# Ranking edges by bin: two bins counted in one fp16 column, one rank instruction for four tiles, and fixed places in a zero-filled row table

## The chip, the cores and the metric

The kernel runs on one core of one Trainium2 chip. The metric is the device time of one launch in microseconds, the median of several runs. The profile is of one execution on that core. In names of engines, PE is TensorE, PEld its weight load, DVE is VectorE, ACT is ScalarE, POOL is GpSimd and SP is SyncE, which here issues most of the transfers.

## The reference

There are 50,000 nodes with 128 channels and 50,000 edges (src, dst); the edges come sorted by dst. Two graph layers are applied, each behind a layer norm and a ReLU.

```python
h = relu(layernorm(x))
ef = ssp(gaussians(edge_weight) @ Wf1 + bf1) @ Wf2 + bf2
agg = segment_sum((h @ W_lin.T)[src] * ef, dst, 50000)
x = x + ssp(agg @ Wm1 + bm1) @ Wm2 + bm2
h = relu(layernorm(x))
neigh = h[dst] @ W_neigh.T + b_neigh
out = x + h @ W_self.T + b_self + segment_sum(neigh, src, 50000) / max(count(src), 1)
```

So the first sum goes by dst, in which the edges are sorted, and the second by src, in which they are not. Rows of `neigh` therefore have to be brought into the order of src before they can be summed.

## The kernel before, in words

Rows and edges are padded to 50,176, which are 392 tiles of 128 and 98 quads of four tiles. A bin is 256 nodes, so there are 196 bins (`BINS`), two to a quad. The program has three parts, one after the other, with all engines meeting between them.

**Setup** (lines 346 to 586) finds for each edge its place in a table of rows ordered by bin. Each edge of a tile lies on its own partition; `onehot` holds for each of the 392 tiles a row of 196 numbers, one where the bin of the edge is. It is made in 14 chunks of 28 tiles, ten on DVE by one comparison each (`bin_onehots`, L410) and four on ACT (L573 and L576). PE counts the bins of each pair of tiles as the chunks come (L529). DVE takes the counts (L457 and after), PE sums them over pairs (L534 to L539), and DVE makes `base`, the first free place of each bin for each pair of tiles (L467 to L471). Then come the ranks: for each of 196 pairs PE adds the edges of the same bin ahead of each edge in its tile (L546, a triangular matrix whose diagonal is a large mark) to the bin's base (L547), 392 columns to a PSUM bank, and the place is read out of it: on DVE as the maximum of each row (L474, 140 pairs), on ACT as a sum behind a ReLU that removes the rest (L585, 56 pairs). Between the last one-hot and the counts DVE also does the checks of the windows (L425 to L454); their result `starts` is stored by SP (L370) and loaded again as one row (L372). POOL gathers the keys of some tiles (L498) and splits the biases (L503 to L515). SP issues all loads first, and then fills the pad rows at the end of three tables (L365 to L368).

**The main part** (to line 1207) is a loop over 98 quads that is skewed by hand: each engine's `step` gives the stages of up to 18 quads in a fixed order. The last of them writes each edge's row of `neigh`, with a one and the edge's src behind it (130 numbers), into `row_table` at its place, by four indirect transfers of POOL to a quad (`scatter`, L814).

**The last part** (from line 1208) is a loop over 98 quads. SP reads the first places of the quad's two bins from `bin_row` and loads 320 rows (`BCAP`) from each into one half of the partitions (L1246 to L1249). DVE compares the rows' src with the nodes (L1273, L1276), PE sums by 40 matmuls (L1304), ACT divides by the count (L1320), POOL adds (L1339), and ACT's queue stores the result.

Of the kernel before, what the change touches and what calls it, by code (L numbers as in the profile page):

```python
# [9 lines left out]
P = 128  # L10
QT = 4
QROWS = QT * P
QUADS = -(-N_ROWS // QROWS)
ROWS = QUADS * QROWS
# [12 lines left out]
DVE_BANKS, ACT_BANKS = (0, 1, 4, 5), (2, 3, 6, 7)  # L27
# [8 lines left out]
PAIRS = TILES // 2  # L36
GROUP = 64
GROUPS = -(-PAIRS // GROUP)
ACT_PAIRS = PAIRS // 7 * 2
DVE_PAIRS = PAIRS - ACT_PAIRS  # L40
CHUNKS = 14
ACT_CHUNKS = (3, 6, 9, 13)
MARK = 65536.0
# [112 lines left out]
def gnn_kernel(nc, ins, out_dram):  # L156
    f32, i32, bf16 = mybir.dt.float32, mybir.dt.int32, mybir.dt.bfloat16
# [4 lines left out]
    with ExitStack() as ctx:  # L162
# [13 lines left out]
        row_dram = dram("row_table", [ROWS + BCAP, RW])  # L176
# [28 lines left out]
        weights_loaded = sem("weights_loaded")  # L205

        pads = sb("pads", [P, 3 * RW])
# [25 lines left out]
        bin_row = sb("bin_row", [1, BINS], i32)  # L233
        pos = sb("pos", [P, TILES], i32)
        reach = sb("reach", [P, TILES // 2, WT])
# [44 lines left out]
        with ExitStack() as sems:  # L280
# [33 lines left out]
            neg_bin = sems.enter_context(nc.sbuf_tensor("neg_bin", [P, TILES], f32))  # L314
            apart = sems.enter_context(nc.sbuf_tensor("apart", [P, TILES // CHUNKS, BINS], bf16))
            violations = sems.enter_context(nc.sbuf_tensor("violations", [P, 6], f32))
            violated = sems.enter_context(nc.sbuf_tensor("violated", [P, 1], f32))
            part = sems.enter_context(nc.sbuf_tensor("part", [P, 12, C], f32))
            partb = sems.enter_context(nc.sbuf_tensor("partb", [P, 12, C], bf16))
            bins = sems.enter_context(nc.sbuf_tensor("bins", [P, TILES], i32))  # L320
            binf = sems.enter_context(nc.sbuf_tensor("binf", [P, TILES], f32))
            onehot = sems.enter_context(nc.sbuf_tensor("onehot", [P, PAIRS, 2 * BINS], mybir.dt.float8e4))
            tri_b = sems.enter_context(nc.sbuf_tensor("tri_b", [P, P], bf16))
            ends2_b = sems.enter_context(nc.sbuf_tensor("ends2_b", [P, 2 * P], bf16))
            prefix_b = sems.enter_context(nc.sbuf_tensor("prefix_b", [P, P], bf16))
            select = sems.enter_context(nc.sbuf_tensor("select", [P, GROUP, P], bf16))
            pair_counts = sems.enter_context(nc.sbuf_tensor("pair_counts", [P, GROUPS, 2, BINS], f32))
            pair_sums = sems.enter_context(nc.sbuf_tensor("pair_sums", [P, GROUPS, BINS], bf16))
            total = sems.enter_context(nc.sbuf_tensor("total", [P, BINS], f32))
            running = sems.enter_context(nc.sbuf_tensor("running", [P, BINS], f32))  # L330
            bin_start = sems.enter_context(nc.sbuf_tensor("bin_start", [P, BINS], f32))
            over = sems.enter_context(nc.sbuf_tensor("over", [P, BINS], f32))
            base = sems.enter_context(nc.sbuf_tensor("base", [P, GROUPS, 2, BINS], i32))
            base_parts = sems.enter_context(nc.sbuf_tensor("base_parts", [P, GROUPS, 2, BINS], i32))
            base_b = sems.enter_context(nc.sbuf_tensor("base_b", [P, GROUPS, 2, BINS], bf16))
            posf = sems.enter_context(nc.sbuf_tensor("posf", [P, TILES], f32))
            onehots, select_ready, pairs_counted = s0("onehots"), s0("select_ready"), s0("pairs_counted")
# [11 lines left out]
            def _(sp):  # L349
# [24 lines left out]
                sp.wait_ge(pads_set, 16 * 4)  # L374
# [3 lines left out]
            def _(dve):  # L378
# [10 lines left out]
                link(nc.vector.memset(violations[:], 0.0))  # L389
                dve.wait_ge(dst_loaded, 16 * 5)  # L390
# [13 lines left out]
                link(nc.vector.tensor_scalar(bins[:], src_nat[:], 8, None, ALU.logical_shift_right))  # L404
                link(nc.vector.tensor_copy(binf[:], bins[:]))
                nc.vector.tensor_scalar(neg_bin[:], binf[:], -1.0, None, ALU.mult).then_inc(neg_ready, 1)
# [6 lines left out]
                bin_onehots(0)  # L413
                dve.wait_ge(weights_loaded, 16 * (len(weights) + len(rows)))

                nc.vector.tensor_copy(ends2_b[:], ends2[:])
# [1785 lines left out]
```

## Time and profile before

| what | value |
|---|---|
| median of 3 runs | 1727.57 us (1727.44 to 1730.19) |
| the profiled execution's own time | 1730.19 us |
| its span | 1730.2 us |
| setup, to the last instruction of DVE | 0 to 167.7 us |
| main part | 168 to 1440 us |
| last part | 1440 to 1730 us |
| busy over the span | PE 1550.4, DVE 1414.7, ACT 1137.0, POOL 1085.9 us |

An engine's busy time is a sum over the span; what a change in one part is worth has to be read in that part. A row of the timeline gives the start, the time to the end of the group, the engine, line and operation, what is written and read with partitions times elements, how many instructions the row merges, and in brackets how long the engine was idle before it and for what. Instructions of one engine overlap a little: the distance between starts is what each one costs.

### The profile page before, as it was taken

The page shows a single profiled execution, that of the slowest core. Times are in us where ns is not written, and L with a number is a line of the kernel's source. Part 1 is how long each engine was busy: PE and PEld are TensorE (multiplying, and loading weights), DVE is VectorE, ACT ScalarE, POOL GpSimd, SP SyncE. Part 2 cuts the span into 40 slices and gives each one's busy share as a digit, 9 for nine tenths or more (in the row PEclk, how much of TensorE's full clock was granted, in tenths as well). Part 3 has the DMA queues.
Part 4 walks back from the last instruction along what each step waited for, and adds up shares of the span by engine and source line. Part 5 has one row for each costly group of instructions (what it writes and reads, how often), then busy time and mean ns, then how long its engine had stood idle before and what let it go on. Part 6 is the DMA issues. An engine that isn't in the chain of part 4 may idle for free. (4 is left out here: it accounts for less than half of the span.)

```text
span 1730.2 us, 52569 instructions
## 1 busy us (share of the span) xinstructions
PE 1550.4 (90%) x14618; PEld 1214.4 (70%) x14618; DVE 1414.7 (82%) x4723; ACT 1137.0 (66%) x2695; POOL 1085.9 (63%) x943
## 2 busy tenths in 40 slices
PE   3688689999999999999999999999999845998996
PEld 1344457777777777777777777777777744888886
DVE  8998468988888898888898888888988724788886
ACT  6957677877877777777777777777774311344443
POOL 6930543477666666666676677776763463677776
PEclk9889689999999999999999999999999967999999
DMA  3000255777777777777777776777766545899997
GB/s 94 0 1 9 72 138 156 201 219 225 211 227 214 220 225 212 223 217 220 224 216 224 216 205 198 206 202 199 210 188 191 146 142 163 250 281 272 272 280 210
DMA packets 281446, 327.75 MB, mean 189 GB/s; under 512 B 42556, under 2 KB 208958, under 8 KB 281348
## 3 DMA queue, kind: packets, MB, share of 16 engines
q1 hardware_dynamic: 204356, 248.84, 49.6%
q0 software_dynamic: 25248, 52.08, 10.9%
q10 hardware_dynamic: 51744, 25.70, 5.2%
q8 instruction: 40, 0.66, 0.2%
q14 instruction: 58, 0.48, 0.1%
HBM read 206.74 MB, written 119.72 MB: 189 GB/s over the span
## 5 line engine op out<-in xcount | busy, mean ns | idle before, releaser
L803 POOL DMA_INDIRECT xg<-in_x,srcs x392 | 414.3, 1057 | 354.9 <-issue 238.1
L814 POOL DMA_INDIRECT row_table<-row_out,posq x392 | 387.7, 989 | 169.2 <-issue 114.7
L1304 PE MATMUL psum<-bin_rows,bin_hot 64*128 64x129 f32 x3920 | 249.9, 281 | 47.7 <-DVE bin_hot L1276 46.6
L1304 PEld LDWEIGHTS psum<-bin_rows,bin_hot 64*128 64x128 f32 x3920 | 232.2, 192 | 65.5 <-DVE bin_hot L1276 50.9
L1146 PE MATMUL psum<-hwin,hotT 64*128 64x128 f32 x2352 | 165.3, 289 | 16.4 <-DMA hwin<-h_table 13.5
L1146 PEld LDWEIGHTS psum<-hwin,hotT 64*128 64x128 f32 x2352 | 147.1, 196 | 29.7 <-issue 17.5
L1046 ACT ACTIVATE xn<-xg,shift,rstd 128x128 f32<-128x128 f32 x392 | 161.0, 493 | 0.8 <-DVE shift L868 0.6
L1134 PE MATMUL psum<-hot,win 64*128 64x128 f32 x2352 | 159.2, 282 | 1.2 <-DVE hot L898 1.2
L1276 DVE TENSOR_TENSOR bin_hot<-iota,bin_rel 128x1280 f32<-128x1280 f32 x98 | 148.3, 1514 | 4.3
L1134 PEld LDWEIGHTS psum<-hot,win 64*128 64x128 f32 x2352 | 140.3, 189 | 13.4 <-DVE hot L898 1.5
L1112 PEld LDWEIGHTS psum<-wneigh,nhT 128*128 128x128 f32 x784 | 96.1, 192 | 70.3 <-issue 70.0
L1052 ACT ACTIVATE nhT<-psum 128x512 f32<-128x512 f32 x98 | 58.6, 598 | 125.1 <-PE psum L1118 118.7
L1125 PE MATMUL psum<-basis,wf 50*128 50x512 f32 x196 | 114.3, 664 | 24.6 <-DVE su L875 18.2
L1320 ACT ACTIVATE x<-psum,inverse 128x128 f32<-128x128 f32 x200 | 57.2, 369 | 105.1 <-DVE inverse L1286 105.1
L1023 ACT ACTIVATE nclamp<-psum,cols 128x512 f32<-128x512 f32 x98 | 67.3, 687 | 79.6 <-PE psum L1168 79.6
L1112 PE MATMUL psum<-wf,su 128*128 128x128 f32 x784 | 118.5, 296 | 0.0
L1112 PEld LDWEIGHTS psum<-wf,su 128*128 128x128 f32 x784 | 99.3, 199 | 23.3 <-issue 23.3
L1112 PE MATMUL psum<-wm,nsu 128*128 128x128 f32 x784 | 113.8, 288 | 0.0
L1112 PE MATMUL psum<-wneigh,nhT 128*128 128x128 f32 x784 | 113.3, 288 | 0.0
L1168 PE MATMUL psum<-aggs,wm 128*128 128x512 f32 x196 | 109.6, 641 | 2.5 <-ACT aggs L1052 2.5
L1112 PEld LDWEIGHTS psum<-wm,nsu 128*128 128x128 f32 x784 | 95.1, 191 | 22.4 <-issue 22.4
L906 DVE TENSOR_SCALAR comb<-x,nmv,nsmall 128x128 f32<-128x128 f32 x392 | 110.0, 357 | 0.1
(167 smaller groups left out, 3572.8 us busy)
## 6 DMA issues: line engine op xcount, KB each, us to landing
win<-msg_table SPq DMA_DIRECT2D x392, 96.8 KB
hwin<-h_table SPq DMA_DIRECT2D x392, 96.0 KB
bin_rows<-row_table SPq DMA_DIRECT2D x196, 162.5 KB, 3.6
msg_table<-msgw SPq DMA_DIRECT2D x98, 258.0 KB
nx<-in_x_nodes SPq DMA_DIRECT2D x98, 256.0 KB
h_table<-h1s SPq DMA_DIRECT2D x98, 256.0 KB
y_table<-ys SPq DMA_DIRECT2D x61, 256.0 KB
out<-xg ACTq DMA_DIRECT2D x50, 256.0 KB, 4.1
```

The source lines that it names most:

```text
L803: nc.gpsimd.indirect_dma_start(out=xg[:, par, t, :], out_offset=None, in_=ins["x"], in_offset=bass.IndirectOffsetOnAxis(ap=srcs[:, par, t: ...
L814: nc.gpsimd.indirect_dma_start(out=row_dram, out_offset=bass.IndirectOffsetOnAxis(ap=posq[:, par, t:t + 1], axis=0), in_=row_out[:, par, t ...
L906: last = nc.vector.tensor_scalar(nxn[:, t, :], x1[:, par, t, :], nmv[:, t, 0:1], nrstd[:, t:t + 1], ALU.subtract, ALU.mult)
L1023: nc.scalar.activation(c, ups, ACT.Relu, bias=high, scale=-1.0).then_inc(done, 1)
L1046: last = nc.scalar.activation(out[:, t, :], source[:, t, :], ACT.Relu, bias=shift_[:, t:t + 1], scale=rstd_[:, t:t + 1])
L1112: last = nc.tensor.matmul(ps[:, t * P:(t + 1) * P], left[:, t * P:(t + 1) * P], weights_[:], start=(b is None), stop=(b is None or t == QT ...
L1125: nc.tensor.matmul(u_ps[:], wf1[at:at + BASIS, :], basis[at:at + BASIS, slot, :], start=True, stop=True).then_inc(e_u, 1)
L1134: last = nc.tensor.matmul(tile_ps(agg_at, 2 * g + h), win[half_of(h), par, g, w, 0:C], hot[half_of(h), par, g, w, :], start=(w == 0), stop ...
L1146: last = nc.tensor.matmul(tile_ps(rows_at, 2 * g + h), hotT[half_of(h), par, g, w, :], hwin[half_of(h), par, g, w, :], start=(w == 0), sto ...
L1168: nc.tensor.matmul(nu_ps[:], wm1[:], aggs[:], start=True, stop=True).then_inc(n_u, 1)
L1276: nc.vector.tensor_tensor(bin_hot[:, par, :, :], iota4[:, 0:BIN].unsqueeze(1).broadcast_to([P, BT, BIN]), bin_rel[:].unsqueeze(2).broadcas ...
L1304: last = nc.tensor.matmul(bank[2 * slot + b][:, h * MW:(h + 1) * MW], bin_hot[half_at(b), slot % 2, w, h * P:(h + 1) * P], bin_rows[half_a ...
```

## The change

- A bin's count is no longer a column of its own. Column k of 98 stands for the quad k; an edge of its lower bin adds 1 there and one of its upper bin 1/1024. The one-hots are fp16 and half as wide (98), and are made by one `tensor_scalar` for each tile, with two scalars that differ by partition (the column and the number), eleven chunks on DVE and three on ACT.
- With 98 columns a tile, four tiles fill the 392 columns: 98 count matmuls for 196, and 98 rank units for 196, 84 read by DVE and 14 by ACT. Sums over units are made in f32.
- Each bin has its 320 rows at a fixed place in the table, so `bin_start`, `bin_row` and the prefix over bins are gone. The table has 62,720 rows, and seven transfers of SP fill it with zeros in setup, from one run of 364 zeros read again and again (1,456 bytes each). The first scatter waits for them.
- In the last part SP issues one load of 128 partitions for a quad in place of two register reads and two loads of 64.
- The checks of the windows on DVE move from ahead of the counts to behind the base.
- The two counts are taken apart again, and the bin's place added, by twelve operations of DVE on 392 columns at step 4 of the main part (`decode_positions`).

```diff
-ACT_PAIRS = PAIRS // 7 * 2
-ACT_CHUNKS = (3, 6, 9, 13)
+ZERO_DMAS = 7
+ZERO_RUN = 364
+ACT_UNITS = QUADS // 7
+ACT_CHUNKS = (3, 7, 11)
+FIELD = 1024.0
...
-                sp.dma_start(row_dram[ROWS:ROWS + 3 * HALF_P, :].rearrange("(p w) c -> p (w c)", p=HALF_P), pads[0:HALF_P, 0:3 * RW]).then_inc(pads_set, 16)
-                sp.dma_start(row_dram[ROWS + 3 * HALF_P:ROWS + BCAP, :].rearrange("(p w) c -> p (w c)", p=HALF_P), pads[0:HALF_P, 0:2 * RW]).then_inc(pads_set, 16)
...
+                for k in range(ZERO_DMAS):
+                    sp.dma_start(row_dram.rearrange("r c -> (r c)").rearrange("(k p r n) -> k p r n", k=ZERO_DMAS, p=P, n=ZERO_RUN)[k, :, :, :],
+                                 pads[:, 0:ZERO_RUN].unsqueeze(1).to_broadcast([P, ZERO_RUNS, ZERO_RUN])).then_inc(table_zeroed, 16)
                 sp.wait_ge(starts_ready, 1)
                 sp.dma_start(off_dram.rearrange("(p g) -> p g", g=QT), starts[:, 0:QT]).then_inc(starts_out, 16)
...
-                def bin_onehots(k):
+                def packed_onehots(k):
                     per = TILES // CHUNKS
-                    nc.vector.tensor_tensor(onehot[:].rearrange("p r (h b) -> p (r h) b", h=2)[:, k * per:(k + 1) * per, :],
-                                            iota4[:, 0:BINS].unsqueeze(1).broadcast_to([P, per, BINS]),
-                                            binf[:, k * per:(k + 1) * per].unsqueeze(2).broadcast_to([P, per, BINS]), ALU.is_equal, saturate=False).then_inc(onehots, 1)
+                    for t in range(k * per, (k + 1) * per):
+                        last = nc.vector.tensor_scalar(onehot[:, t, :], iota_h[:], columnf[:, t:t + 1], packed_one[:, t:t + 1], ALU.is_equal, ALU.mult)
+                    last.then_inc(onehots, 1)
...
-                for r in range(DVE_PAIRS):
+                def take_ranks(r):
                     dve.wait_ge(ranked, r + 1)
...
+                for r in range(DVE_UNITS):
+                    take_ranks(r)
...
-                for n in range(PAIRS):
-                    if n % 7 in (2, 5):
+                for n in range(QUADS):
+                    if n % 7 == 3:
...
+                        if at_first(q, 1):
+                            pool.wait_ge(table_zeroed, 16 * ZERO_DMAS)
...
+                        count, upper, scaled = spare_rows
+                        link(nc.vector.tensor_scalar(scaled, half_bit[:], UNMARK + MARK - 0.34375, None, ALU.subtract))
+                        link(nc.vector.tensor_tensor(count_int, scaled, posf[:], ALU.add))
...
+                        link(nc.vector.tensor_tensor(pos[:], count, slot0[:], ALU.add))
...
-                        for b, start in enumerate(row_values(bin_row, 2 * q, 2, ROWS)):
-                            sp.dma_start(bin_rows[half_at(b), slot, :, :].rearrange("p w c -> p (w c)"),
-                                         row_dram[bass.ds(start, BCAP), :].rearrange("(p w) c -> p (w c)", p=HALF_P)).then_inc(rows_loaded[slot], 16)
+                        sp.dma_start(bin_rows[:, slot, :, :].rearrange("p w c -> p (w c)"),
+                                     row_dram.rearrange("(q p w) c -> q p (w c)", p=P, w=BT)[q, :, :]).then_inc(rows_loaded[slot], 16)
```

How instructions stand in setup on DVE before, from the first one-hot to the checks:

```order
L406 TENSOR_SCALAR neg_bin<-binf 128x392
L410 TENSOR_TENSOR onehot<-iota,binf 128x5488
L416 CAST ends_b<-ends 128x256
L417 CAST prefix_b<-prefix 128x128
L418 CAST tri_b<-tri 128x128
L410 TENSOR_TENSOR onehot<-iota,binf 128x5488 x9
L425 CAST tile_keysf<-tile_keys 98x640
```

and in the changed kernel:

```order
L429 SCALAR_TENSOR_TENSOR neg_key<-columnf,consts,neg_key 128x392
L434 TENSOR_SCALAR onehot<-iota_h,columnf,packed_one 128x98 x28
L439 CAST ends_h<-ends 128x256
L440 CAST tri_h<-tri 128x128
L434 TENSOR_SCALAR onehot<-iota_h,columnf,packed_one 128x98 x280
L446 COPY unit_counts<-psum 128x784
L447 TENSOR_TENSOR half_sums<-unit_counts 128x392
L448 TENSOR_TENSOR unit_sums<-half_sums 128x196
```

Ten long comparisons have become 308 short ones, and the counts come directly behind them.

On SP, the end of setup's queue before:

```order
L365 DMA row_table<-pads 64x390
L366 DMA row_table<-pads 64x260
L367 DMA msg_table<-pads 64x387
L368 DMA h_table<-pads 64x384
L370 DMA block_starts<-starts 98x4
L372 DMA start_row<-block_starts 1x392
```

and in the changed kernel:

```order
L379 DMA msg_table<-pads 64x387
L380 DMA h_table<-pads 64x384
L382 DMA row_table<-pads 3200x1x364 x7
L385 DMA block_starts<-starts 98x4
L387 DMA start_row<-block_starts 1x392
```

The seven fills stand ahead of the two small transfers that setup ends with on SP.

## Rows read from the trace of the kernel before

**Rows 1.** Windows: stretch, busy (instructions) of PE, PEld, DVE, ACT, POOL; clock, DMA share, GB/s

```profile
98.00:168.00 70.00, 67.88 (x393) 37.00 (x391) 67.51 (x144) 51.60 (x224) 5.42 (x12) 0.97 0.00 1
168.00:1440.00 1272.00, 1186.51 (x10094) 921.90 (x10094) 1033.86 (x4117) 906.12 (x1961) 802.02 (x784) 0.96 0.68 196
1440.00:1730.00 290.00, 249.86 (x3920) 232.21 (x3920) 225.77 (x392) 112.06 (x392) 198.87 (x98) 0.96 0.89 257
```

**Rows 2.** Timeline of DVE, from the first one-hots to the bases

```profile
14.96 0.36 DVE L406 TENSOR_SCALAR neg_bin<-binf 128x392 f32<-128x392 f32 x1
15.24 5.87 DVE L410 TENSOR_TENSOR onehot<-iota,binf 128x5488 fp8e4<-128x5488 f32 x1
...
21.50 52.78 DVE L410 TENSOR_TENSOR onehot<-iota,binf 128x5488 fp8e4<-128x5488 f32 x9
74.20 0.74 DVE L425 CAST tile_keysf<-tile_keys 98x640 f32<-98x640 int32 x1
...
85.98 1.79 DVE L457 COPY pair_counts<-psum 128x1568 f32<-128x1568 f32 x1
...
96.17 1.11 DVE L471 CAST base_b<-base_parts 128x1568 bf16<-128x1568 int32 x1
```

**Rows 3.** Timeline of DVE, ranks and the end of setup

```profile
102.13 64.65 DVE L474 TENSOR_REDUCE posf<-psum 128x2 f32<-128x392 f32 x136 [0.74 <-PE psum L547]
...
167.59 0.15 DVE L484 CAST flag<-psum 1x1 int32<-1x1 f32 x1 [0.28 <-PE psum L561]
```

**Rows 4.** Timeline of PE, first ranks

```profile
98.29 0.53 PE L547 MATMUL psum<-base_b,select 128*128 128x392 bf16 x1
98.62 0.53 PE L546 MATMUL psum<-onehot,tri_b 128*128 128x392 fp8e4 x1
```

**Rows 5.** Timeline of ACT, its one-hots and one rank

```profile
16.72 9.87 ACT L573 ACTIVATE apart<-iota,neg_bin 128x196 bf16<-128x196 f32 x28
...
104.82 0.39 ACT L585 ACTIVATE psum<-psum,cols 128x196 f32<-128x196 f32 x1
```

**Rows 6.** Timeline of DVE in the main part, operations with one and two scalars by partition

```profile
1213.04 0.22 DVE L892 TENSOR_SCALAR rel<-win,qhalf 128x6 f32<-128x6 f32 x1
1213.18 1.11 DVE L906 TENSOR_SCALAR comb<-x,nmv,nsmall 128x128 f32<-128x128 f32 x4
1214.20 0.21 DVE L868 SCALAR_TENSOR_TENSOR shift<-emv,cols,rstd 128x4 f32<-128x4 f32 x1
```

**Rows 7.** Timelines of POOL (setup, then last part) and of DVE beside it

```profile
56.86 5.82 POOL L506 CAST partb<-part 128x128 bf16<-128x128 f32 x1
...
103.74 0.61 POOL L515 CAST bias<-part 128x512 bf16<-128x512 f32 x1
...
1607.86 2.02 POOL L1339 TENSOR_TENSOR comb<-nx,y_kept 128x512 f32<-128x512 f32 x1 [0.66 <-ACT nx L1320]
...
1604.22 0.23 DVE L1273 TENSOR_SCALAR bin_rel<-bin_rows,qbin 128x5 f32<-128x5 f32 x1 [0.53 <-issue]
...
1609.26 0.65 DVE L1273 TENSOR_SCALAR bin_rel<-bin_rows,qbin 128x5 f32<-128x5 f32 x1
```

**Rows 8.** Timeline of SP's queue at the end of setup

```profile
18.11 0.60 SPq L368 DMA_DIRECT2D h_table<-pads  x1
...
77.60 0.35 SPq L370 DMA_DIRECT2D block_starts<-starts  x1
79.91 0.22 SPq L372 DMA_DIRECT2D start_row<-block_starts  x1
```

**Rows 9.** Windows: a stretch of the last part, columns as in rows 1

```profile
1540.00:1580.00 40.00, 36.20 (x582) 33.34 (x578) 33.08 (x57) 16.08 (x57) 30.43 (x15) 1.00 0.97 280
```

**Rows 10.** Timeline of DVE in the main part's ramp, where step 4 begins

```profile
206.39 0.38 DVE L842 BATCH_NORM_AGGREGATE emv<-stats 128x2 f32<-128x6 f32 x4
209.22 0.69 DVE L886 TENSOR_TENSOR msgw<-psum,efb 128x512 f32<-128x512 f32 x1 [2.45 <-PE psum L1112]
```

**Rows 11.** The chain of waits, 1440 to the end: shares of it by engine and line

```profile
by line: PE psum L1304 20.7%; DMA bin_rows<-row_table 18.8%; SPq L1248 14.6%; SPq L250 12.2%; issue 12.2%; DVE bin_hot L1276 8.8%; SPq L1258 3.9%; DVE bin_rel L1273 2.7%; POOLq L1206 0.4%; POOL xg L1339 0.4%; DVE caps L1283 0.4%; SPq L85 0.
```

More of the change, by code:

```diff
@@ L232, in gnn_kernel @@
         flag = sb("flag", [1, 1], i32)
-        bin_row = sb("bin_row", [1, BINS], i32)
         pos = sb("pos", [P, TILES], i32)
+        posf = sb("posf", [P, TILES])
+        half_bit = sb("half_bit", [P, TILES])
+        slot0 = sb("slot0", [P, TILES])
         reach = sb("reach", [P, TILES // 2, WT])
@@ L323, in gnn_kernel @@
[L323 to L334, printed above, removed]
@@ new lines, in gnn_kernel @@
+            total = sems.enter_context(nc.sbuf_tensor("total", [P, QUADS], f32))
+            both = sems.enter_context(nc.sbuf_tensor("both", [P, QUADS], i32))
+            upper = sems.enter_context(nc.sbuf_tensor("upper", [P, QUADS], f32))
+            lower_n = sems.enter_context(nc.sbuf_tensor("lower_n", [P, QUADS], f32))
+            over = sems.enter_context(nc.sbuf_tensor("over", [P, 3, QUADS], f32))
+            base = sems.enter_context(nc.sbuf_tensor("base", [P, GROUPS, QT, QUADS], f32))
@@ L408, in bin_onehots @@
-                def bin_onehots(k):
+                nc.vector.tensor_scalar(slot0[:], binf[:], float(BCAP), None, ALU.mult)
+                link(nc.vector.scalar_tensor_tensor(out=half_bit[:], in0=columnf[:], scalar=minus_two, in1=binf[:], op0=ALU.mult, op1=ALU.add))
+                link(nc.vector.tensor_scalar(packed_one[:], half_bit[:], -1.0 / FIELD, 1.0, ALU.mult, ALU.add))
+                link(nc.vector.tensor_scalar(neg_key[:], half_bit[:], -1.0 / 32.0, None, ALU.mult))
+                nc.vector.scalar_tensor_tensor(out=neg_key[:], in0=columnf[:], scalar=minus_two, in1=neg_key[:], op0=ALU.mult, op1=ALU.add).then_inc(neg_ready, 1)
@@ new lines, in _ @@
+                dve.wait_ge(prefix_ready, 1)
+                link(nc.vector.tensor_copy(base[:, :, 0, :], psum[:, 4:4 + GROUPS, 0:QUADS]))
+                for t in range(QT - 1):
+                    link(nc.vector.tensor_tensor(base[:, :, t + 1, :], base[:, :, t, :], unit_counts[:, :, t, :], ALU.add))
+                link(nc.vector.tensor_scalar(base_int[:], base[:], FIELD, None, ALU.mult))
+                nc.vector.tensor_scalar(base_parts[0:GROUP], base_int[0:GROUP], 10, None, ALU.logical_shift_right)
@@ new lines, in _ @@
+                link(nc.vector.tensor_scalar(base_parts[GROUP:P], base_int[GROUP:P], 1023, None, ALU.bitwise_and))
+                nc.vector.tensor_copy(base_h[:], base_parts[:]).then_inc(base_ready, 1)
+                link(nc.vector.tensor_copy(total[:], bank[1][:, 0:QUADS]))
+                nc.vector.tensor_scalar(over[:, 0, :], total[:], float(2 * BCAP) + 0.4, None, ALU.is_gt)
+                link(nc.vector.tensor_scalar(both[:], total[:], 0.34375, None, ALU.add))
+                link(nc.vector.tensor_tensor(upper[:], both[:], total[:], ALU.subtract))
@@ L423, in _ @@
+                link(nc.vector.tensor_scalar(upper[:], upper[:], FIELD, None, ALU.mult))
+                link(nc.vector.tensor_tensor(lower_n[:], both[:], upper[:], ALU.subtract))
+                nc.vector.tensor_scalar(over[:, 1, :], upper[:], float(BCAP), None, ALU.is_gt)
+                link(nc.vector.tensor_scalar(over[:, 2, :], lower_n[:], float(BCAP), None, ALU.is_gt))
+                link(nc.vector.tensor_reduce(out=violations[:, 5:8], in_=over[:], axis=AX.X, op=ALU.add))
                 dve.wait_ge(tiles_in, 16 * (QT + 1))
```

175 lines of the change are left out of this document (100 added, 75 removed).

## The prediction

> **What bounds the kernel now.** I read the program by its parts first [rows 1]. Setup, 0 to 168 us, uses almost no DMA. In its rank stage, 98 to 168, PE is busy 67.88 and DVE 67.51 of 70 us. The main part, 168 to 1440 us, is 93% PE. The last part, 1440 to 1730, has DMA share 0.89, and 0.97 with 280 GB/s once it runs [rows 9]. The change works in setup, puts one piece of work into the ramp of the main part, and takes work of SP's out of the last part. Main loop and last loop keep their arithmetic and their bytes.
>
> Within setup I followed DVE, which is never idle for long: one-hots to 74.20, checks to 85.98, counts and bases to 97.28 [rows 2], ranks from 98.2 to 166.8, the flag at 167.6 [rows 3]. So setup is a chain on DVE, and each term below is a piece of it. The sum is made against the profiled execution, 1730.19 us, which is the highest of the three runs, 2.6 us above the median of 1727.57; the difference goes to the median.
>
> **The change, part by part.**
>
> *Preparing the keys.* DVE has seven more short operations (columns, two casts, `slot0`, `half_bit`, `packed_one`, a second step for `neg_key`) of at most 392 columns. One with an immediate costs 15.24 - 14.96 = 0.28 us [rows 2], one that waits for the one before some 0.4, and the two with three operands some 0.55 (392 columns at about one a cycle of DVE). One-hots start at 17.9, **+2.7**.
>
> *One-hots on DVE.* Before: ten comparisons, 5.87 + 52.78 = 58.65 us [rows 2]. Now 11 x 28 = 308 instructions with two scalars by partition. The nearest row is L906, an f32 instruction with two such scalars on 128 columns: four take 1214.20 - 1213.18 = 1.02, so 0.255 each [rows 6]. An instruction on 392 columns with an immediate costs 0.28 [rows 2]; were the columns all, 128 would cost 0.09 of it. So L906 is mostly fixed cost: if it does two columns a cycle, as the 0.28 implies for L406, 0.19 is fixed. L892, one such scalar on 6 columns, costs 1213.18 - 1213.04 = 0.14 [rows 6], half way, which fits a price for each scalar. 98 fp16 columns add 0.026 to 0.10, for 0.215 to 0.29; the low end falls to 0.15 if L906 did one column a cycle, its fixed cost then being 0.12. To this comes POOL, below. I take 0.24: 308 x 0.24 = 73.9, **+15.3**. Halving the width buys nothing here, since the count of instructions rules.
>
> *POOL beside them.* While DVE ran its long comparisons, an operation of POOL took 5.82 us instead of some 0.6 [rows 7]: it waited for the comparison to end. The last part shows the other direction: `bin_rel` takes 0.65 beside an addition of POOL and ends with it (1609.26 + 0.65 against 1607.86 + 2.02), and 0.23 otherwise [rows 7]. POOL has 52 bias operations in setup, which now fall between short instructions. At 5.42 / 12 = 0.45 us each [rows 1] they are 23 us of work; I count about 8 of it as lost to DVE, the step from 0.215 to 0.24. The Trainium skill ("SBUF — State Buffer", "SBUF: two separate sides") has DVE's two-port modes and POOL share one pair of ports, "an **exclusive lock**, not a bandwidth split"; by it DVE would lose up to all of POOL's time, which is the costly rival below.
>
> *ACT's chunks.* ACT gives three chunks for four; 28 squares took 9.87 at 196 columns [rows 5] and can't take more at 98. They end before 55 us, under DVE's; their cover is DVE's 74 us.
>
> *Last counts.* PE's counting of the last chunk was hidden under the checks. Now DVE waits for it: seven matmuls at 98.62 - 98.29 = 0.33 (the slow clock [rows 4], since PE idles between chunks) and the hand-over, **+2.7**.
>
> *Counts and bases.* Before: 98.21 - 85.98 = 12.2 [rows 2, 3]. Now half the columns: copy 0.95, two sums 0.9, five small f32 matmuls on PE 2.1, base and three additions 1.6, the parts and the cast 2.4, and 2.7 for nine operations on totals behind it: 10.7, **-1.5**. The f32 matmuls are priced at four passes of 98 columns; if they cost one pass, 1.2 less.
>
> *Checks moved.* 85.98 - 74.20 = 11.8 both ways [rows 2]. In their new place they delay DVE's first rank while PE waits on its four banks. No gain, no loss. The gathers of the tile keys, which POOL issues early, have till about 105 us.
>
> *Ranks.* One maximum costs 64.65 / 136 = 0.475 us [rows 3] whether it gives two numbers or four, as it reads 392 columns. 84 for 140: 39.9 for 68.6, first wait included, **-28.7**. PE has seven units (14 matmuls, 2.3 us at the rate of 393 in 67.88 us [rows 1]) in the time DVE takes six (2.85), and ACT four readings of less than 0.59 each (0.39 [rows 5] and the read of the sum); DVE sets the pace.
>
> *End of setup.* Two casts fewer, **-0.3**. Setup ends at 167.6 + 2.7 + 15.3 + 2.7 - 1.5 - 28.7 - 0.3 = 157.8, **9.8 us sooner**.
>
> *The fill.* 62,720 rows of 520 bytes are 32.6 MB. Behind L368's issue it starts at 18.7 [rows 8]. At 280 GB/s [rows 9] it takes 117 us, to 135; if the two small transfers must wait for it, SP ends 4.6 later (2.31 from one issue to the next [rows 8], twice), at 140, under DVE's 157.8. The cover is 18 us; it is gone when the fill runs below 32.6 / (157.8 - 4.6 - 18.7) = 243 GB/s. The rows give 196 [rows 1] to 280 [rows 9]; I take 280, because this is the only stretch that presses DMA, and here nothing reads. The first scatter comes 18 quads later and won't wait.
>
> *Decoding.* Twelve operations of 392 columns, most waiting for the one before, at 0.3 to 0.6: 6.3 us on DVE between 206.8 and 209.2, where it was idle 2.45 [rows 10]. 3.9 come through; half the ramp's steps wait for gathers already issued. I take **+3**, between 0 and 6.
>
> *Last part.* The chain gives SPq L1248 14.6% and L250 12.2% of 290 us [rows 11], 78 us, which one load in place of two and no register reads would cut by more than half. But the bytes are the same and DMA is at 0.97 [rows 9]; a load issued sooner waits longer. The first load and the first few quads, before the queue is full, can gain. Bounds 0 and 8; I take **-3**.
>
> Sum: -9.8 + 3 - 3 = -9.8: 1720.4 for the profiled execution, 1717.8 at the median. **Forecast 1718.**
>
> **Rivals.**
>
> *A. Cheap one-hots.* If the scalars cost nothing like this (0.15), 308 x 0.09 = 28 us more is saved: 1690. For it: L906 can be read so. Against it: L892 with 6 columns already costs 0.14.
>
> *B. Costly one-hots.* POOL's 23 us come fully out of DVE (66.2 + 23 = 89.7 with rounding), or each instruction costs 0.29: +15.8, 1734, slower than before. It decides from 0.272 us an instruction on. For it: `bin_rel`. The page's lock above is this rival. Against it: L906 runs beside POOL's gathers at a steady 0.255.
>
> *C. The fill bounds setup.* `block_starts` waits behind 32.6 MB in SP's queue. At 196 GB/s [rows 1] it ends at 185, SP at 190, 22 us later than setup ended before: 1727.6 + 22.4 + 3 - 3 = 1750, slower. It loses to before from 32.6 / (167.6 - 4.6 - 18.7) = 226 GB/s down. For it: no row shows a pure store of this size. Against it: 280 GB/s while reading and writing. The Trainium skill ("DMA: Bandwidth & Descriptors", "Queues, rings and completion order") says that descriptors of one ring are consumed in ring order; no run here shows it, and without that rule this rival has no mechanism.
>
> *D. PE stays at the slow clock in the ranks.* It is then busy less than before. 14 matmuls at 0.33 are 4.6 us for seven units: 64.7 for 39.9, 1743. Against it: the granted clock was 0.97 in that stage [rows 1], and PE is still busy 80% of it.
>
> *E. The change does nothing.* If the instruction that reads four numbers took twice as long, ranks would be the same length or longer. The row reads the same 392 columns, so hardly.
>
> **How the numbers follow.** About 0.2% (3.5 us) is what a measurement of this kernel can tell from no change. The forecast holds 0.53 (1710 to 1728 with the bounds of its terms; 0.45 of it faster, 0.08 the same). A 0.12, faster. B 0.18, of which 0.13 slower and 0.05 the same. C 0.10 and D with E 0.07: 0.01 faster, 0.04 the same, 0.12 slower. That makes faster 0.58, same 0.17, slower 0.25. The range reaches over most of A and B and the near half of C: 1692 to 1741.
>
> **What would show it.** Right: one-hots of DVE of 0.22 to 0.26 us, ending near 92; `starts` near 110; ranks 40 us long at 0.475 each; the fill landed before 140; DVE's flag near 158; the last part's steady interval unchanged. Wrong: `start_row` issued later than 150 (C), one-hots ending before 75 (A) or after 100 (B), a clock of 0.5 between 120 and 155 (D), or a last part shorter by over 8 us, which would mean that DMA at 0.97 was not its bound.

## The result, and the profile after

The changed kernel takes 1779.08 us (median of 4 runs, 1777.61 to 1782.83) against 1727.65 for the kernel before beside it: ratio 1.0298, 95% interval 1.028 to 1.0315. That is 51 us slower where 10 us faster was forecast, and above the stated range, which ended at 1741. The profiled execution spans 1776.0 us against 1730.2. One of the seven runs of the experiment `k_at230` (2178 us, granted clock 0.65) is a slow one and is left out of its ratio.

The windows of the changed kernel, by the parts and with the columns of [rows 1], and one stretch of the main loop:

```profile
98.00:168.00 70.00, 44.81 (x200) 16.83 (x200) 58.44 (x148) 23.95 (x119) 7.40 (x8) 0.77 0.34 105
168.00:1440.00 1272.00, 1184.65 (x9885) 921.69 (x9887) 1024.31 (x4083) 897.06 (x1946) 767.07 (x744) 0.96 0.66 190
1440.00:1776.00 336.00, 269.44 (x4131) 248.60 (x4129) 252.43 (x423) 117.47 (x401) 238.51 (x132) 0.92 0.83 242
...
400.00:1000.00 600.00, 549.41 (x4556) 432.00 (x4558) 466.18 (x1861) 408.02 (x885) 369.56 (x356) 0.94 0.67 196
```

The kernel before in that last stretch:

```profile
400.00:1000.00 600.00, 589.81 (x5152) 459.40 (x5154) 524.51 (x2101) 460.86 (x1002) 409.78 (x403) 1.00 0.76 219
```

In the same 600 us PE does 4556 matmuls instead of 5152, and every other engine is some 10% less busy, although the main loop's code is the same. So the loss is there. Setup and last part gained more than was forecast. DVE's timeline of the setup, to be laid beside [rows 2, 3]:

```profile
17.98 6.99 DVE L434 TENSOR_SCALAR onehot<-iota_h,columnf,packed_one 128x98 f16<-128x98 f16 x28
...
25.19 64.42 DVE L434 TENSOR_SCALAR onehot<-iota_h,columnf,packed_one 128x98 f16<-128x98 f16 x280
...
92.17 0.97 DVE L446 COPY unit_counts<-psum 128x784 f32<-128x784 f32 x1 [2.56 <-PE psum L560]
...
102.89 0.49 DVE L470 CAST tile_keysf<-tile_keys 98x640 f32<-98x640 int32 x1
...
118.70 35.64 DVE L503 TENSOR_REDUCE posf<-psum 128x4 f32<-128x392 f32 x75 [0.74 <-PE psum L577]
...
155.07 0.15 DVE L512 CAST flag<-psum 1x1 int32<-1x1 f32 x1 [0.28 <-PE psum L591]
```

The flag comes at 155.07 against 167.59 [rows 3]: 12.5 us sooner. SP's queue, to be laid beside [rows 8], and a window inside the fill:

```profile
17.71 79.90 SPq L382 DMA_DIRECT2D row_table<-pads  x7
105.74 5.12 SPq L385 DMA_DIRECT2D block_starts<-starts  x1
120.60 0.22 SPq L387 DMA_DIRECT2D start_row<-block_starts  x1
```

```profile
20.00:100.00 80.00, 33.10 (x108) 14.20 (x108) 74.65 (x312) 36.87 (x87) 25.39 (x53) 0.73 1.06 341
```

The fill runs at 341 GB/s. From `block_starts` to `start_row` it is now 120.60 - 105.74 = 14.9 us against 2.31 [rows 8]: the small transfer waits for the large ones ahead of it in its queue, but the second one is issued 34 us before DVE's flag ends the setup.

Where the main loop loses its time is seen at the back edge of the first rolled loop, steps 20 to 71, 13 passes of four. DVE's first operation of a pass, then its group between 400 and 1000 us, after and before:

```profile
454.93 0.96 DVE L933 TENSOR_TENSOR hot<-iota,rel 128x768 f32<-128x768 f32 x1 [4.50 <-issue]
```

```profile
L933 DVE TENSOR_TENSOR hot<-iota,rel 128x768 f32<-128x768 f32 x45 | 42.4, 943 | 62.5 <-issue 62.5
```

```profile
L898 DVE TENSOR_TENSOR hot<-iota,rel 128x768 f32<-128x768 f32 x50 | 46.7, 934 | 2.9 <-issue 2.9
```

The idle time before it, 62.5 us in this stretch against 2.9, is "issue": DVE waits for nothing that the profile shows as work. The profile has it in another place, the transfers that carry instructions. The row of queue 14 (packets, MB, share) over the whole span, after and before:

```profile
q14 instruction: 117, 0.96, 0.2%
```

```profile
q14 instruction: 58, 0.48, 0.1%
```

The extra packets, 8 KB each, lie almost all in the loop. Queue 14 from 420 to 980 us in the changed kernel:

```profile
q14 instruction: 51, 0.42, 0.3%
```

The same window of the kernel before has no such row. 51 packets in 560 us are five to each pass of 53.9 us. Two of the five go out while DVE is idle ahead of the `hot` at 454.93. Queue 14 from 450.3 to 454.9 us:

```profile
q14 instruction: 2, 0.02, 0.9%
```

### The profile page after: what moved, and what is told of

Read it like the earlier page. It is cut to its first block and busy times, and to the rows that moved or that the text cites. A ratio compares the mean times of both kernels' runs of the same rounds, so it can differ in the third digit from the quotient of the medians.

```text
span 1776.0 us, 51603 instructions
## 1 busy us (share of the span) xinstructions
PE 1532.0 (86%) x14320; PEld 1201.3 (68%) x14320; DVE 1420.2 (80%) x4989; ACT 1077.2 (61%) x2554; POOL 1043.0 (59%) x943
## 3 DMA queue, kind: packets, MB, share of 16 engines
q0 software_dynamic: 25248, 52.08, 10.5%
## 5 line engine op out<-in xcount | busy, mean ns | idle before, releaser
L849 POOL DMA_INDIRECT row_table<-row_out,posq x392 | 394.7, 1007 | 166.4 <-issue 116.6
L1362 PEld LDWEIGHTS psum<-bin_rows,bin_hot 64*128 64x128 f32 x3920 | 228.2, 189 | 58.6 <-DVE bin_hot L1334 44.6
L933 DVE TENSOR_TENSOR hot<-iota,rel 128x768 f32<-128x768 f32 x98 | 91.8, 937 | 64.0 <-issue 64.0
L1161 PE MATMUL psum<-bias,ones 3*128 3x512 bf16 x294 | 82.4, 404 | 67.4 <-DVE h1s L961 64.6
L1111 ACT ACTIVATE aggs<-psum 128x512 f32<-128x512 f32 x98 | 57.9, 591 | 125.3 <-PE psum L1193 120.2
L1171 PE MATMUL psum<-wf,su 128*128 128x128 f32 x784 | 127.9, 312 | 0.0
L1171 PEld LDWEIGHTS psum<-wf,su 128*128 128x128 f32 x784 | 107.7, 213 | 25.4 <-issue 25.4
```

The lines of the kernel that those rows point to most:

```text
L849: nc.gpsimd.indirect_dma_start(out=row_dram, out_offset=bass.IndirectOffsetOnAxis(ap=posq[:, par, t:t + 1], axis=0), in_=row_out[:, par, t ...
L933: nc.vector.tensor_tensor(hot[:, par, :, :, :], by_half(iota4[:])[:, 0, :, :].unsqueeze(2).broadcast_to([P, 2, WT, P]), rel[:].unsqueeze(3 ...
L1111: nc.scalar.activation(out, ps, func).then_inc(done, 1)
L1161: nc.tensor.matmul(ps[:], ones3[at:at + 3, :], bias3[at:at + 3, b, :], start=True, stop=False)
L1171: last = nc.tensor.matmul(ps[:, t * P:(t + 1) * P], left[:, t * P:(t + 1) * P], weights_[:], start=(b is None), stop=(b is None or t == QT ...
L1362: last = nc.tensor.matmul(bank[2 * slot + b][:, h * MW:(h + 1) * MW], bin_hot[half_at(b), slot % 2, w, h * P:(h + 1) * P], bin_rows[half_a ...
```

## The experiments

The start of `su` (DVE) of a few quads, minus that of the same quad in the kernel before, in us, from the profiled executions (a pass is four quads; the first rolled loop is 20 to 71, the second 76 to 95), and the last `bin_hot`:

| quad | after | a_align | b_nop10 | a_nop32 | k_at230 | k_at236 |
|---|---|---|---|---|---|---|
| 0 | -12.8 | -13.0 | -0.5 | -13.3 | -11.8 | -12.3 |
| 16 | -11.3 | -9.4 | -0.4 | -10.8 | -8.1 | -8.7 |
| 20 | -11.3 | -9.4 | -0.4 | -10.5 | -2.5 | -2.6 |
| 24 | -2.5 | -4.9 | 5.1 | -9.9 | -2.6 | 4.3 |
| 48 | 30.9 | -7.2 | 40.3 | -11.4 | -3.5 | 40.3 |
| 68 | 60.7 | -6.7 | 71.9 | -12.8 | -2.5 | 67.6 |
| 76 | 58.7 | -8.9 | 70.0 | -14.5 | -3.7 | 65.6 |
| 92 | 59.2 | -8.5 | 69.9 | 16.3 | -3.8 | 66.0 |
| last bin_hot | 46.0 | -17.9 | 67.5 | 7.9 | -17.4 | 59.0 |

**Where the loop stands.** Theory I: the DVE body of the first rolled loop is 278 instructions (the trace has 278 records of DVE in a pass); if it touches three blocks of 256, it is fetched again in every pass. Nothing is to be seen of that in the loop's code. Rivals were the transfers (longer table, zeros, fixed places) and the decoding.

`a_nop64`, `a_nop32` (33 in place of 65) on the changed kernel, `b_nop10` (11) on the kernel before. In the traces DVE's first back edge comes 64, 32 and 10 records later, so one of the added instructions takes the place of another each time:

```diff
+                for _ in range(65):
+                    nc.vector.engine_nop()
                 dve.wait_ge(dst_loaded, 16 * 5)
```

> The changed kernel with idle instructions put on DVE while it waits for the keys at the start, so many that all that follows stands 64 places later in DVE's program; no work is changed. The body of the first rolled loop of the main part is 278 DVE instructions, waits and register moves counted, and stands 1205 instructions from DVE's start, against 939 in the kernel before; by remainders of 256 that is 181 against 171. Theory I (placement): the body no longer lies within two blocks of 256 instructions, so each of its 13 passes fetches it again and DVE waits about 5.4 us at the back edge. 64 further on (remainder 245 plus what the loader puts ahead, so past the block's end) it lies in two blocks again: 13 x 5.4 = 70 us come back, time 1709 us (1704 to 1716), no 8 KB instruction fetches between 400 and 980 us, PE granted about 1.00 there. Theory D (transfers: zero-filled, longer row table or fixed places slow the loop) and theory C (the decoding at step 4 and what it delays): nothing of that is touched, time stays 1779 us, up to 4 us more for the added instructions.

Measured: 1715.32 us, ratio 0.992 (0.9889 to 0.9951). By the ratios (1.0298 and 0.992) the idle instructions bring back 65 us. Queue 14 has one packet from 420 to 980 us.

> The changed kernel with fewer such instructions at the same place: everything stands 32 places later. Theory I: the first loop's body (remainder 181 + 32) has passed the block's end and lies in two blocks again, but the second loop's body (276 instructions, remainder 161 + 32 = 193 plus some 54 to 63 of the loader's, over 236) now does not: the 70 us of steps 20 to 72 come back and the 5 passes of steps 76 to 96 lose 5 x 5.4 = 27 us instead; time 1736 us (1728 to 1745), with 8 KB fetches only in about 1150 to 1400 us. Theories C and D: 1779 us, the loss where it was.

Measured: 1741.53 us, ratio 1.006 (1.004 to 1.0081). The table shows the loss where it was foretold: none over quads 20 to 76, where the lead even grows by 4 us, then from -14.5 at quad 76 to 16.3 at quad 92. Queue 14 from 1080 to 1240 us, where after and before have 6 and no packets:

```profile
q14 instruction: 15, 0.12, 0.2%
```

> The kernel before with so many idle instructions on DVE, while it waits for the keys, that all that follows stands 10 places later, nothing else. Theory I: remainder 171 + 10 = 181, as in the changed kernel, so the first loop's body crosses into a third block: +70 us, time 1797 us (1788 to 1803), five 8 KB fetches a pass from 400 us on. Theories C and D: 1728 us, no change.

Measured: 1798.96 us, ratio 1.0396 (1.0362 to 1.043). Ten places, filled with instructions that cost nothing to be seen (quads 0 to 20 in the table), make the kernel before 4% slower. Its stretch of the main loop is that of the changed kernel above:

```profile
400.00:1000.00 600.00, 550.88 (x4587) 431.87 (x4585) 466.69 (x1878) 409.22 (x890) 368.01 (x358) 0.94 0.68 197
```

`a_align`, DVE alone:

```diff
+    if align:
+        eng.addr_align(256, offset=32, max_nops=4)
     rounds(first, KEEP_AT, False)
```

> The changed kernel with a directive ahead of the first rolled loop on DVE that places the next instruction 32 places past a multiple of 256 whatever stands before it (the padding is branched over). The second loop then starts some 492 places on, remainder 12. Theory I: both bodies lie in two blocks, time 1709 us (1704 to 1716), as with 64 added. Theories C and D: 1779 us.

Measured: 1711.0 us, ratio 0.9891 (0.986 to 0.9921). The row of `hot` from 400 to 1000 us is back to that of the kernel before, and so is the stretch:

```profile
L935 DVE TENSOR_TENSOR hot<-iota,rel 128x768 f32<-128x768 f32 x51 | 47.6, 933 | 3.6 <-issue 3.6
```

```profile
400.00:1000.00 600.00, 590.94 (x5164) 460.64 (x5162) 526.27 (x2103) 460.49 (x1004) 403.92 (x402) 1.00 0.76 220
```

Fill, fixed places and decoding are all in this kernel, so they aren't the loss.

`k_at230` and `k_at236` are `a_align` with another offset.

> a_align with 230 in place of 32: the body of the first rolled loop on DVE (278 instructions) starts two instructions later, at place 232 past a multiple of 256, and ends at 510. The second loop's body falls at 212 (232 + 236 places past two multiples) and ends at 488. Theory I, exact form (a body runs without fetches when it touches two blocks of 256 instructions, and pays when it touches a third): fits, ratio to the kernel before 0.989 (0.986 to 0.992), as a_align. Theory T (the engine fetches ahead, so a body that ends shortly before the third block pays too): +70 us, ratio 1.03.

> The same with 236: the body starts at place 238 and ends at 516, four instructions into a third block; the second loop's body ends at 494. Theory I, exact form: the third block is touched, 13 x 5.4 = 70 us, ratio 1.03 (1.025 to 1.035), some 50 fetches of 8 KB more. Rival U (the limit is elsewhere, for instance the body's place against blocks of another size): ratio 0.989.

Measured: ratio 0.9936 (0.9911 to 0.996) for 230, and 1.0347 (1.0314 to 1.038) for 236. The first is some 8 us above the expected 0.989, and above its range. The table shows 5.6 us lost once, between quads 16 and 20, where DVE branches over the padding into the body, and nothing at the back edges after. That the padding costs this is argued and not shown: `a_align` also branches over padding and loses nothing there, but 4.5 us in the pass after, and `a_nop64`, without padding, loses 2.5 in that pass. By the last `bin_hot` the profiled execution of `k_at230` is level with that of `a_align`. The groups of `hot` from 400 to 1000 us, at 230 and at 236:

```profile
L935 DVE TENSOR_TENSOR hot<-iota,rel 128x768 f32<-128x768 f32 x50 | 46.7, 934 | 3.0 <-issue 3.0
```

```profile
L935 DVE TENSOR_TENSOR hot<-iota,rel 128x768 f32<-128x768 f32 x45 | 42.1, 935 | 55.1 <-issue 55.1
```

Six places decide 71 us (1790.23 - 1718.9). The edge lies where the body's end passes place 512, counted from a multiple of 256. What the runs don't tell is the size of the block. With blocks of 128, of which three fit and a fourth doesn't, the edge would be at the same places in every run here: the first bodies that ran free would start at most 106 places past a multiple of 128, and those that paid later (`k_at230` at 232 - 128 = 104, `k_at236` at 110; for the kernels without a directive this uses the loader's addition, worked out below). A body placed at 120, where the two readings differ, was not run.

**Whether PE has the same.** `g_pe240` is `a_align` with PE's loop put at 240 in the same way.

> a_align with PE's first rolled loop placed too: its body, 296 instructions, starts 240 places past a multiple of 256, so that it touches three blocks of 256 (as it stands in all kernels so far it touches two); the second loop's body falls 50 places past one, in two blocks. Theory P (each engine fetches its own body again in every pass, and the back edge costs PE as much as DVE): 13 x 5.4 us, time 1781 us (1765 to 1790), 8 KB or 16 KB fetches in every pass. Theory Q (PE's instructions wait in its queue, and the fetch is hidden behind matmuls): 1711 us (1709 to 1716) with the fetches there.

Measured: 1706.26 us, ratio 0.9886 (0.9847 to 0.9926). That is Q's time, but without Q's reason: there are hardly any fetches to hide. Queue 14 from 420 to 980 us, where the other instruction queue (8) has no row at all:

```profile
q14 instruction: 2, 0.02, 0.0%
```

The count of 296 takes each matrix product of the program as one instruction. The traces have more: one pass is 408 MATMUL and 416 LDWEIGHTS records and 68 of waits, registers and the branch, 892 in all, the same in the kernel before. If each record is an instruction in PE's memory, the body spans at least four blocks of 256 wherever it stands, and this run moved nothing that matters. The answer is then in every trace: PE repeats 892 records a pass, and the kernel before has no instruction packet from 420 to 980 us.

**The last part.** `g_half` is `a_align` with two half loads, both of which DVE waits for; `h_reg` is `g_half` with their places in registers, as in the kernel before, read from a row that one more operation of DVE makes in setup:

```diff
-sp.dma_start(bin_rows[:, slot, :, :].rearrange("p w c -> p (w c)"),
-             row_dram.rearrange("(q p w) c -> q p (w c)", p=P, w=BT)[q, :, :]).then_inc(rows_loaded[slot], 16)
+for b in range(2):
+    sp.dma_start(bin_rows[half_at(b), slot, :, :].rearrange("p w c -> p (w c)"),
+                 row_dram.rearrange("(q p w) c -> q p (w c)", p=P, w=BT)[q, half_at(b), :]).then_inc(rows_loaded[slot], 16)
...
-dve.wait_ge(rows_loaded[slot], 16 * (2 * turn + n // 4) + 16)
+dve.wait_ge(rows_loaded[slot], 32 * (2 * turn + n // 4) + 32)
```

```diff
-for b in range(2):
+for b, start in enumerate(row_values(place_row, 2 * q, 2, TABLE2_ROWS - BCAP)):
     sp.dma_start(bin_rows[half_at(b), slot, :, :].rearrange("p w c -> p (w c)"),
-                 row_dram.rearrange("(q p w) c -> q p (w c)", p=P, w=BT)[q, half_at(b), :]).then_inc(rows_loaded[slot], 16)
+                 row_dram[bass.ds(start, BCAP), :].rearrange("(p w) c -> p (w c)", p=HALF_P)).then_inc(rows_loaded[slot], 16)
```

> The changed kernel, its first rolled loop on DVE placed as in a_align, with the last part's rows loaded in two halves of 64 partitions at fixed places instead of one load of 128 partitions. It asks where the 8 to 9 us come from that the last part gained (predicted 3). Theory H1 (one load in place of two): the halves give it back, the last part takes 9 us more, time 1720 us (1717 to 1723). Theory H2 (the fixed place, known without a register read, and its fixed alignment in memory): the halves keep it, 1711 us (1709 to 1714).

> g_half with the places of its two half loads read into SP's registers from a row of numbers, as in the kernel before; the numbers are the same fixed places, the bytes and the loads are those of g_half. From the first to the last bin_hot the last part takes 272.0 us in the kernel before, 262.5 us in g_half. Theory K (the register reads between SP's wait and its loads, part of every load's way, are what the last part got rid of): 271 us again, time 9 us over a_align, ratio to the kernel before 0.995 (0.992 to 0.997). Theory L (the fixed place in memory, no register involved: rows of a bin always start at the same multiple): 262.5 us, ratio 0.990 as in g_half.

Measured: `g_half` 1708.09 us, ratio 0.9898 (0.9857 to 0.9939), `h_reg` 1718.69 us, ratio 0.992 (0.9893 to 0.9947). The intervals overlap, so the medians alone don't settle it; the length of the last part in the traces does. From the first to the last `bin_hot` it is 272.0 us before, 262.0 after, 262.7 in `a_align`, 262.5 in `g_half`, 271.1 in `h_reg`. `b_nop10`, which has the last part of the kernel before, takes 267.3, and no trace without the reads more than 264.0 (`a_nop64`). So it is the register reads and the addresses made from them (`row_values`, L262 in `h_reg`, L250 before), not the count of loads, and their price lies between 3 and 10 us. The chains of waits from 1540 to 1700 us, `g_half` and then `h_reg`:

```profile
by line: PE psum L1365 43.9%; DVE bin_hot L1337 25.4%; DVE bin_rel L1334 11.8%; issue 9.1%; DVE caps L1344 3.1%; DVE inverse L1347 1.1%; DVEq L1334 1.0%; POOLq L1267 0.8%; POOL xg L1400 0.8%; ACT nx L1381 0.7%; DVEq L86 0.6%; DVEq L154 0.5%
```

```profile
by line: SPq L1311 22.6%; SPq L262 17.5%; DMA bin_rows<-row_table 17.1%; PE psum L1367 12.6%; issue 12.6%; DVE bin_hot L1339 7.5%; SPq L1321 6.3%; DVE bin_rel L1336 2.4%; SPq L92 0.6%; SPq L1308 0.5%; SPq L154 0.4%; DVEq L1336 0.3%; DVE cap
```

With the reads, 40% of the chain is SP reading and issuing; without them SP is not in it, and the last part is a chain of DVE and PE. The share isn't the price. Of the 8.6 us between the two, 6.3 fall on the first 16 quads (44.5 and 50.8 us) and 2.4 on the other 81 (218.0 and 220.4).

**The fill.** `g_fill2`:

```diff
+for k in range(ZERO_DMAS):
+    sp.dma_start(spare_dram.rearrange("r c -> (r c)").rearrange("(k p r n) -> k p r n", k=ZERO_DMAS, p=P, n=ZERO_RUN)[k, :, :, :],
+                 pads[:, 0:ZERO_RUN].unsqueeze(1).to_broadcast([P, ZERO_RUNS, ZERO_RUN])).then_inc(table_zeroed, 16)
 for k in range(ZERO_DMAS):
     sp.dma_start(row_dram.rearrange("r c -> (r c)").rearrange("(k p r n) -> k p r n", k=ZERO_DMAS, p=P, n=ZERO_RUN)[k, :, :, :],
...
-pool.wait_ge(table_zeroed, 16 * ZERO_DMAS)
+pool.wait_ge(table_zeroed, 32 * ZERO_DMAS)
```

> a_align with a second table of the same size filled with zeros ahead of the row table, so 63.7 MB in place of 31.8 MB written, in the same queue. The fill ends at 118 us now, at some 337 GB/s; doubled it ends at 118 + 94 = 212 us. Theory R (a queue lands its transfers in order, so the row of block starts, which the end of the setup waits for, lands behind the fill): the setup ends at about 214 us instead of 158 us, time 1767 us (1758 to 1775). Theory S (only the bandwidth is shared, the small row passes the fill, and only the first scatter waits for the zeros): the setup ends at 158 us, the first scatter at 212 us instead of about 182 us, +20 to +30 us, time 1736 us (1728 to 1745).

Measured: 1765.19 us, ratio 1.023 (1.0189 to 1.0272). SP's queue:

```profile
94.67 94.39 SPq L388 DMA_DIRECT2D row_table<-pads  x7
189.10 13.16 SPq L391 DMA_DIRECT2D block_starts<-starts  x1
210.63 0.22 SPq L393 DMA_DIRECT2D start_row<-block_starts  x1
```

Theory R, and a second half that it didn't have: SP itself is held at the issues of the fill until 189 (that the queue is then full is the likely reason and isn't shown), and only the 21 us from there to 210.63 are the small transfer's wait behind the fill. Rival C's mechanism is real; its rate was not.

**The one-hots.** `g_act5` is `a_align` with

```diff
-ACT_CHUNKS = (3, 7, 11)
+ACT_CHUNKS = (1, 4, 7, 9, 12)
```

> a_align with five of the fourteen groups of one-hots on ACT instead of three. In a_align ACT has done its three groups (10.3 us each) at 50 us while DVE goes on to 92 us (6.5 us a group). Theory G (DVE's one-hots bound this stretch of the setup): two groups less are 13 us less on DVE, ACT ends its five at about 72 us, the one-hots end at about 79 us, and everything after starts 13 us earlier: 1698 us (1693 to 1703). Theory F (the fill bounds the setup as soon as DVE is faster, rival C of the prediction): the fill ends at 118 us and the row of block starts lands behind it, under 125 us; the setup can end no earlier, which would leave at least 10 of the 13 us, so it differs from G only if the end stays at 155 us: 1711 us.

Measured: 1699.5 us, ratio 0.984 (0.98 to 0.988). DVE takes up the counts at 80.37 in place of 92.32, and ACT's last group ends at 71.1, while DVE's own end at 78.2, so DVE still sets the time:

```profile
80.37 0.97 DVE L448 COPY unit_counts<-psum 128x784 f32<-128x784 f32 x1 [2.17 <-PE psum L562]
```

```profile
68.54 2.58 ACT L608 ACTIVATE onehot<-apart,consts 128x2744 f16<-128x2744 f16 x1
```

This is the fastest version measured: 1.6% under the kernel before. Of that 12 us come from this line by the traces (flag at 142.83 against 154.83 in `a_align`), 9 by the ratios.

`h_long` makes the one-hots by two long instructions a group, after two casts of the columns and numbers to fp16:

```diff
-for t in range(k * per, (k + 1) * per):
-    last = nc.vector.tensor_scalar(onehot[:, t, :], iota_h[:], columnf[:, t:t + 1], packed_one[:, t:t + 1], ALU.is_equal, ALU.mult)
-last.then_inc(onehots, 1)
+of, wide = slice(k * per, (k + 1) * per), [P, per, QUADS]
+link(nc.vector.tensor_tensor(onehot[:, of, :], iota_h[:].unsqueeze(1).broadcast_to(wide), column_h[:, of].unsqueeze(2).broadcast_to(wide), ALU.is_equal))
+nc.vector.tensor_tensor(onehot[:, of, :], onehot[:, of, :], packed_h[:, of].unsqueeze(2).broadcast_to(wide), ALU.mult).then_inc(onehots, 1)
```

> a_align with DVE's packed one-hots made by two long instructions a group of 28 tiles (comparison, then product with the packed number by broadcasting, 2744 columns each) in place of 28 short ones; 11 groups. The short ones take 71.5 us in a_align (308 x 0.232). Theory M (a long instruction takes about 1.05 ns a column, as the kernel before's comparison did): 22 x 2.95 = 65 us, 7 us less, time 7 us under a_align, ratio 0.985 (0.983 to 0.988). Theory N (fp16 in and out makes the long ones twice as fast): 22 x 1.5 = 33 us, then PE's counting at 0.49 us a unit of four (98 x 0.49 = 48 us) still fits, so up to 38 us less: ratio 0.967 or more. The other side: the product is slowed by its broadcast operand and costs more than 4 us each, ratio over 0.992.

Measured: 1712.54 us, ratio 0.9888 (0.9865 to 0.9912), no different from `a_align`'s 0.9891. The operations:

```profile
18.90 3.02 DVE L438 TENSOR_TENSOR onehot<-iota_h,column_h 128x2744 f16<-128x2744 f16 x1
21.95 3.02 DVE L439 TENSOR_TENSOR onehot<-onehot,packed_h 128x2744 f16<-128x2744 f16 x1
```

2744 fp16 columns in 3.02 us are 1.10 ns each, so fp16 doesn't halve it (not N). 22 of them are 68 us busy by the trace, against 71.5 for 308 short ones. The counts start 2.5 us sooner (89.8), which the median doesn't show. Theory M's price for a column holds, but its 7 us were 2.5.

## Why the prediction was wrong

**Setup, -9.8 forecast, -12.5 measured.** Its terms, forecast and measured: keys +2.7 and +2.7 (17.98 - 15.24 [rows 2]). One-hots +15.3 and +12.8: 6.99 + 64.42 = 71.4 us, 0.232 each, in the range that L906 and L892 gave [rows 6]. The two parts of the forecast's 0.24 can be told apart by the starts: POOL's bias operations run from 21.2 to 49.6 us, and until then DVE's instructions follow each other at 0.25 to 0.30 us in the mean, after it at 0.216, the low end that was worked out. POOL costs DVE some 5 us in place of the 8 that were counted, and its own operations no longer wait 5.82 us [rows 7]. Last counts +2.7 and +2.6. Counts and bases 10.7 and 102.89 - 92.17 = 10.7. Moved checks 11.8 and 10.4. Ranks 39.9 and 41.1 (113.29 to 154.38). Rivals A and B are refuted by the one-hots, D by the ranks' length and a granted clock of 1.00 from 120 to 155 us, E by the price of one maximum of four numbers, 35.64 / 75 = 0.475 us. (In rival B 66.2 + 23 is 89.2, not 89.7; nothing hangs on it.)

**The fill, forecast as hidden, and it is.** It ran at 341 GB/s, not 280, so the cover was 34 us instead of 18. `g_fill2` shows what the rival would have cost.

**Decoding, +3.** It takes from 187.43 to 193.7 us, the 6.3 us that were worked out. What comes through is about half of the 3: the lead falls by 1.5 us from quad 0 to quad 20 in the changed kernel and by between 0 and 3.6 in `a_align`, `g_half` and `g_pe240`.

**Last part, -3 forecast, -10.0 measured.** The mechanism was there, register reads and loads of SP [rows 11], but it was cut to 3 because DMA was 0.97 busy at 280 GB/s [rows 9]. That share was no proof of a bound: the changed kernel moves 283 GB/s at 0.98 and is faster, and `h_reg` puts 8.6 us back with SP's reads alone. The changed kernel over the window 1600 to 1640 us:

```profile
1600.00:1640.00 40.00, 37.15 (x598) 34.30 (x596) 36.58 (x60) 16.62 (x59) 31.05 (x16) 1.00 0.98 283
```

This is the sign that the prediction named ("shorter by over 8 us"). Its picture was still half right: 4.9 of the 10.0 us come in the first 16 quads (48.9 and 44.0 us), where it looked for the gain; the steady interval went from 2.75 to 2.69 us a quad, where it expected none. And since `b_nop10` is 4.7 us shorter than the kernel before with the same code there, up to half of the 10.0 may be the luck of one execution.

**The step that failed** is in the first paragraph: "Main loop and last loop keep their arithmetic and their bytes", so the main loop was costed at nothing. It keeps its instructions but not their place. DVE's program is 266 instructions longer ahead of it, 308 short one-hots in place of ten comparisons above all, and the first body moved from place 171 to 181 in its block of 256 (counted in the program, without what the loader puts ahead). `b_nop10` and the kernel before bound that addition, if the edge is at 512: with it 171 + 278 must stay within 512 and 181 + 278 must not, so it is 54 to 63. In `b_nop10` the first loop then loses 72.3 us from quad 20 to quad 68, which is 12 back edges of 6.0 us (the expectations counted 13 passes of 5.4; the last pass has no edge to pay). The changed kernel loses 72.0 in the same way, and DVE's idle time over these quads grows from 69.7 to 142.6 us: 60 of the 73 stand before `hot`. The changed kernel thus adds up, quad by quad: -12.8 at quad 0, +1.5 to quad 20, +72.0 to quad 68, -2.0 and +0.5 to quad 96, -3.1 to the first `bin_hot`, -10.0 to the last and -0.3 behind it: 45.8 us, which is what lies between the two profiles.

The Trainium skill ("Runtime: NRT & Kernel Launch", "Instruction fetch mechanics") says that an engine holds two blocks of 256 instructions, that fetching ahead is sequential, and that a taken branch to a target outside these two forces a fetch; `k_at230` and `k_at236` agree to within six places, though they would agree with three blocks of 128 as well. It gives PE four times the memory, 2048 instructions, and the traces agree: 892 records a pass are more than 512, and the loop has no fetch. The page also has the refill in units of 16 KB, 256 instructions; DVE's packets here were of 8 KB. By that size (an estimate from the page's figure) five of them are 640 instructions, more than twice the body. That this page bore on a change to the setup was missed.

With the placement put right the change is a gain: `a_align` is 1.1% faster, some 19 us, where 10 was forecast; the difference is some 7 of the last part and 3 of the setup. So the terms of the forecast were near, and what it had wrong was to take an unchanged loop for one that costs the same.

**Open.** The trace doesn't show where the loader put PE's body in `g_pe240`; the directive is the one that moved DVE's. Why a pass fetches five packets of 8 KB, and whether DVE's block is 256 or 128 instructions, was not tested. A run without the fill was not made, since the last part would read rows that nobody wrote, so what it takes from the work beside it is unknown.

## What to carry to other kernels

Before you call a loop untouched, count the instructions ahead of it on each engine: on DVE bodies of 276 and 278 had places where they fit and places where they didn't, and ten instructions far away decided. An alignment directive ahead of the loop settles it for later edits too. The sign is idle time put down to "issue" on the first operation of a pass, with instruction packets all through the loop. A DMA share of 0.97 doesn't by itself show that DMA is the bound: look whether the issuing engine stands in the chain of waits, and test what its register reads cost.

## What the runs showed of the hardware

- A DVE loop body of 278 instructions that ends past place 512 (starts counted from a multiple of 256) costs 6.0 us at each back edge (`b_nop10`, 12 edges), and one of 276 costs 7.7 us (`a_nop32`, 30.8 us over quads 76 to 92, 4 edges). A start at 232 ran free and one at 238 paid.
- PE shows nothing of this with 892 records a pass.
- Zeros from SBUF to memory in seven transfers of 4,550 KB run at 341 GB/s (share 1.06), and at 349 in `g_fill2`, more than any stretch of the last part, which reads and writes (283).
- Behind these fills SP is held at the issue itself (79.9 us for the seven in the changed kernel), and from `block_starts` to `start_row` it takes 14.9 to 21.5 us in place of 2.3.
- A DVE instruction with two scalars by partition on 98 fp16 columns takes 0.216 us with POOL idle and 0.25 to 0.30 beside POOL's operations; 2744 columns with a broadcast operand in fp16 take 3.02 us.
